# Scattering expert results home inside the block turns, with layer 0's blocks one turn earlier

**Profile.** How to read it: one execution, slowest core, us unless ns; L and a number is a source line. 1 busy time by engine, 2 the same in 40 slices (tenths; PEclk the granted TensorE clock), 3 DMA queues, 4 the chain that set the end, 5 groups by cost and what they waited for, 6 DMA issues and landing times.

```text
span 1879.8 us, 43262 instructions
## 1 busy us (share of the span) xinstructions
PE 1576.0 (84%) x12679; PEld 1003.4 (53%) x12679; DVE 1199.9 (64%) x3418; ACT 765.7 (41%) x1715; POOL 405.2 (22%) x520
## 2 busy tenths in 40 slices
PE   5378799999788669999984688888897799999998
PEld 4123566666423558878773255555553355555554
DVE  6756455655778576666674456665667577777774
ACT  1033344455344323333330255555554144444444
POOL 2466000100457111111133400000007200000000
PEclk9577899999989679999985689999999599999999
DMA  8122565666222000000001323434331111111110
GB/s 248 49 79 69 178 195 178 182 204 180 77 65 61 1 1 1 0 0 0 0 1 38 103 80 109 123 123 123 109 93 56 39 44 47 45 45 45 45 45 10
DMA packets 136539, 145.10 MB, mean 77 GB/s; under 512 B 15176, under 2 KB 118400, under 8 KB 136192
## 3 DMA queue, kind: packets, MB, share of 16 engines
q1 hardware_dynamic: 104192, 106.20, 18.8%
q10 hardware_dynamic: 26112, 25.17, 4.4%
q0 software_dynamic: 6144, 12.60, 2.2%
HBM read 104.65 MB, written 39.52 MB: 77 GB/s over the span
## 4 chain that ended last, share of the span: by engine, by line
PE 57%; DVE 21%; issue 10%; POOL 6%; DMA 3%; DVEq 1%; SPq 1%; ACT 1%; ACTq 0%; POOLq 0%
PE pO L709 8%; PE pH L603 6%; PE pY L611 6%; PE pT_ L577 5%; PE pH L509 5%; DVE X L1322 4%; DVE mx L1288 3%; PE pS L656 3%; PE pT_ L575 3%; PE pS L678 3%; PE pS L542 2%; POOL sorted_x L942 2%; DVE stk L1295 2%; PE pT_ L493 2%; POOL XN L960 2%
## 5 line engine op out<-in xcount | busy, mean ns | idle before, releaser
L823 ACT ACTIVATE pex<-pT_ 128x512 f32<-128x512 f32 (+1 forms) x768 | 428.3, 562 | 562.9 <-PE pT_ L577 317.7
L1288 DVE TENSOR_REDUCE mx<-pS 128x2 f32<-128x512 f32 x512 | 346.6, 689 | 121.8 <-PE pS L554 109.5
L577 PE MATMUL pT_<-stk 32*128 32x256 f16 x1024 | 199.6, 284 | 72.1 <-DVE mx L1288 32.9
L554 PE MATMUL pS<-stk 32*128 32x256 f16 x1024 | 209.7, 293 | 22.5 <-DVEq L1032 17.6
L709 PE MATMUL pO<-pex,va 128*9 128x256 f32 (+1 forms) x3072 | 199.6, 380 | 2.0 <-ACT pex L823 2.0
L816 ACT ACTIVATE wb<-pH,b 128x256 f32<-128x256 f32 x256 | 107.3, 470 | 189.4 <-PE pH L509 189.4
L910 POOL CAST qk<-qkf 128x512 f16<-128x512 f32 x48 | 29.6, 618 | 648.8 <-DVE qkf L1261 327.8
L577 PEld LDWEIGHTS pT_<-stk 32*128 32x128 f16 x1024 | 55.1, 93 | 193.9 <-issue 80.8
L509 PE MATMUL pH<-XT,w 128*128 (+1 forms) x512 | 134.1, 385 | 0.0
L603 PE MATMUL pH<-xsT,wb 128*128 128x128 f32 x888 | 131.8, 293 | 1.8 <-ACT hbs L794 1.8
L611 PE MATMUL pY<-wb,hbs 128*128 128x128 f32 x888 | 125.3, 284 | 2.2 <-DVE ysb L1309 2.2
(11 more groups left out here) (191 smaller groups left out, 2800.5 us busy)
## 6 DMA issues: line engine op xcount, KB each, us to landing
wb<-in_w SPq DMA_DIRECT2D x111, 514.0 KB, 3.8
stk<-packed_qk ACTq DMA_DIRECT2D x96, 256.0 KB, 2.7
packed_qk<-qk SPq DMA_DIRECT2D x144, 128.0 KB, 2.1
xsb<-sorted_x SPq DMA_DIRECT2D x111, 64.0 KB, 3.3
sorted_y<-ysb SPq DMA_DIRECT2D x111, 64.0 KB, 3.0
sorted_x<-wb SPq DMA_DIRECT2D x3, 1536.0 KB, 12.8
X<-in_x SPq DMA_DIRECT2D x4, 512.0 KB, 5.8
w<-in_w SPq DMA_DIRECT2D x2, 1024.0 KB, 7.5
```

The costliest lines, as they stand in the source:

```text
L554: return pe.matmul(bank[:, part * T:(part + 1) * T], stk[rows, side, j, part * P:(part + 1) * P], stk[rows, side, j, T:2 * T], start=True, ...
L577: return pe.matmul(bank[:, part * T:(part + 1) * T], key, stk[rows, side, j, 0:T], start=True, stop=True)
L823: act.activation(pex[:, k % 8, 0:n], bank[:, 0:n], ACT.Exp).then_inc(s("T_free"), 1)
L1288: ins = dve.tensor_reduce(mx[:, :, j, col], bank.rearrange("p (c n) -> p c n", c=2), AX.X, ALU.max)
```

**Starting point.**

| what | us |
|---|---|
| three runs | 1875.08, 1877.98, 1882.16 (median 1877.98) |
| the profiled execution | 1881.61, span 1879.8 |
| TensorE busy | 1576.0 (84%) |
| VectorE busy | 1199.9 (64%) |
| ScalarE busy | 765.7 (41%) |
| GpSimd busy | 405.2 (22%) |
| mean granted TensorE clock | 0.905 of full |

**Reference program.**

```python
xn = layernorm(x); x = x + attn0(xn) + moe0(xn)   # 16 heads, RoPE; 8 experts of 512, top 2, capacity 1280
xn = layernorm(x); x = x + scan1(xn) + moe1(xn)   # linear recurrence; 15 experts, top 3, and a shared one
xn = layernorm(x); x = x + attn2(xn) + moe2(xn)   # 16 heads, RoPE; 8 experts of 512, top 1
xn = layernorm(x); x = x + attn3(xn) + ffn3(xn)   # 16 heads, ALiBi, causal; dense gated 384
```

**Modification.**

- The sorted rows get a 129th element: where the row's result belongs in `home_y` (1 + token for the first choice, 1 + 4096 + token for the second; unused places carry a row of their own behind those). The vector copies it beside the result, and GpSimd scatters the 128 result rows home right behind each Y. The store to `sorted_y` and the 96 indirect gathers go; plain loads of four tiles each take their place.
- A place of the ring is loaded again only when the result scattered from it has landed (`homed`), and SyncE issues that load two blocks later in its order (`HOME_LAG`). The rings keep their sizes.
- Layer 0's blocks run in turns 2 to 9; its 64 scatters into `sorted_x` are 8, 18, 19, 19 in turns -2 to 1, all first choices ahead of all second ones, with a wait between them. Layer 2's 32 are 6, 13, 13 in turns -2 to 0.
- The search for the capacity moves from turns 1 to 10 to turns 2 to 11. The adding up is spread over turns 11 to 15 in layer 0, and from turn 14, head 6, in layer 2.
- The vector's first memset (`wb`) goes; `sorted_x`, now one tensor a layer, is filled from a constant in DRAM.

```diff
-BLOCK_TURNS = {0: range(3, 11), 2: range(1, 14)}
-SCATTERS = {0: {-2: 6, -1: 13, 0: 15, 1: 15, 2: 15}, 2: {-2: 16, -1: 16}}
-SEARCH_TURNS = range(1, 11)
-GATHER_FROM = {0: (11, 0), 2: (14, 2)}
-COMBINE_FROM = {0: 12, 2: 15}
+BLOCK_TURNS = {0: range(2, 10), 2: range(1, 14)}
+SCATTERS = {0: {-2: 8, -1: 18, 0: 19, 1: 19}, 2: {-2: 6, -1: 13, 0: 13}}
+SEARCH_TURNS = range(2, 12)
+COMBINE_FROM = {0: (11, 0), 2: (14, 6)}
+HOME_LOADS = {0: {11: range(0, 6), 14: range(6, 8)}, 2: {14: range(0, 8)}}
+HOMES_A_LOAD = 4
+HOME_LAG = 2
...
 # GpSimd
+                        if kind == "Y" and l in SORTED:
+                            place_ = place_in(turn, k)[0]
+                            pool.wait_ge(s("Y_free"), PRIMED + turn.use("Y") + local + 1)
+                            settle(pool, sem("pool_settled"))
+                            pool.indirect_dma_start(
+                                YH, bass.IndirectOffsetOnAxis(ap=home[:, place_:place_ + 1], axis=0),
+                                ysb[:, place_, :], None).then_inc(sem(f"homed{place_}"), 16)
...
+                        if choice == 1 and t == 0:
+                            pool.wait_ge(sem("sorted_out"), 16 * NT)
+                            chain.link(pool.tensor_copy(XN[:, :, P], homef[:, 1, :]))
...
 # VectorE
-            dve.memset(wb[:, :, :], 0.0).then_inc(sem("zeroed"), 1)
...
-                        dve.wait_ge(sem(f"ys_out{place_}"), PRIMED - 16 + tokens_in(turn, nth))
+                        dve.tensor_copy(home[:, place_:place_ + 1], xsb[:, place_, P:P + 1])
                         dve.tensor_copy(ysb[:, place_, :], yb[:, 0:P]).then_inc(s("Y_free"), 1)
...
 # SyncE
-                        sp.wait_ge(s("Y_full"), PRIMED + done)
-                        if turn.loop is not None or per * turn.n - first + k + ring < BLOCKS[l]:
-                            load(l, place_, next_)
-                        store(l, place_, this)
+                    elif kind == "Y" and l in SORTED and k >= HOME_LAG:
+                        refill(turn, k - HOME_LAG)
...
+                for k in range(max(0, nb - HOME_LAG), nb):
+                    refill(turn, k)
...
+            def refill(turn, k):
+                l = turn.layer
+                ring, per = IN_FLIGHT[l], BLOCKS_A_TURN[l]
+                first = per * BLOCK_TURNS[l][0]
+                if turn.loop is None and per * turn.n - first + k + ring >= BLOCKS[l]:
+                    return
+                place_, nth = place_in(turn, k)
+                sp.wait_ge(sem(f"homed{place_}"), tokens_in(turn, nth))
+                load(l, place_, turn.count(per, k + ring - first))
```

More of the change, by code:

```diff
@@ L40 @@
 SEARCH_BITS = 30
-SHARED_SIGNALS = ("ys_out0", "ys_out1", "ys_out2", "ys_out3", "ys_out4", "ys_out5", "stats", "rstd", "xn_ready", "turned", "xts_ready",
+SHARED_SIGNALS = ("stats", "rstd", "xn_ready", "turned", "xts_ready",
                   "logits", "logits_copied", "shifted", "exp_logits", "gates", "counted", "summed")
@@ L63 @@
 MAXBLOCKS = max(BLOCKS.values())
+HOMES = 1 + max(TOPK[l] for l in SORTED) * NT * P
 ZEROED_BLOCKS = 24
 BLOCKS_A_TURN = {0: 9, 2: 3}
-BLOCK_TURNS = {0: range(3, 11), 2: range(1, 14)}
-SCATTERS = {0: {-2: 6, -1: 13, 0: 15, 1: 15, 2: 15}, 2: {-2: 16, -1: 16}}
-SEARCH_STEPS, SEARCHES_A_TURN = 5, 3
-SEARCH_TURNS = range(1, 11)
-CAPACITY_TURN = 11
-GATHER_FROM = {0: (11, 0), 2: (14, 2)}
-GATHERS_A_HEAD = {0: {11: 1, 12: 1, 13: 1, 14: 1, 15: 1}, 2: {14: 3, 15: 4}}
-COMBINE_FROM = {0: 12, 2: 15}
-GATHERS = 8
+BLOCK_TURNS = {0: range(2, 10), 2: range(1, 14)}
+SCATTERS = {0: {-2: 8, -1: 18, 0: 19, 1: 19}, 2: {-2: 6, -1: 13, 0: 13}}
+SEARCH_STEPS, SEARCHES_A_TURN, MARKS_A_SEARCH = 5, 3, 6
+SEARCH_TURNS = range(2, 12)
+CAPACITY_TURN = 12
+COMBINE_FROM = {0: (11, 0), 2: (14, 6)}
+HOME_LOADS = {0: {11: range(0, 6), 14: range(6, 8)}, 2: {14: range(0, 8)}}
+HOMES_A_LOAD = 4
+HOME_LAG = 2
 WROW = 2 * FF + NF
@@ L112 @@
 Y_BANKS = {0: 1, 1: 2, 2: 1, 3: 1}
-LOOPS = {0: (3, 11), 1: (2, 14), 2: (2, 14), 3: (2, 14)}
+LOOPS = {0: (2, 10), 1: (2, 14), 2: (2, 14), 3: (2, 14)}
 PROJECT_AT, VALUES_AT = 6, 8
@@ L266, in enter, with pad @@
         self.n = 0
+    def pad(self, n):
+        self.eng.sem_inc(self.sem, n)
+        self.n += n
     def leave(self):
@@ L296, in build @@
         XT = sb("XT", [P, B * T])
-        XN = sb("XN", [P, NT, P])
+        XT_tiles = XT[:, :].rearrange("p (t e) -> p t e", e=P)
+        XN = sb("XN", [P, NT, P + 1])
         wb = sb("wb", [P, RING_IN, WROW])
         wb2 = sb("wb2", [1, RING_IN, P])
-        xsb = sb("xsb", [P, RING_IN, P])
+        xsb = sb("xsb", [P, RING_IN, P + 1])
+        home = sb("home", [P, RING_IN], U32)
+        homef = sb("homef", [P, 2, NT])
         xsT = sb("xsT", [P, RING3, P])
@@ L318, in build @@
         blockno = sb("blockno", [P, MAXBLOCKS])
-        XS = nc.dram_tensor("sorted_x", [MAXBLOCKS * P, P], F32, kind="Internal").ap()
+        XS = {l: nc.dram_tensor(f"sorted_x{l}", [BLOCKS[l] * P, P + 1], F32, kind="Internal").ap() for l in SORTED}
         QK = nc.dram_tensor("packed_qk", [P, PARTS, 2 * T], F16, kind="Internal").ap()
-        YS = nc.dram_tensor("sorted_y", [MAXBLOCKS * P, P], F32, kind="Internal").ap()
+        YH = nc.dram_tensor("home_y", [HOMES + MAXBLOCKS * P, P], F32, kind="Internal").ap()
         wr = {l: sb(f"wr_{l}", [P, EXPERTS[l]]) for l in EXPERTS}
@@ L414, in build @@
             "ld_id": [(ident[:, :], d["c_ident"])],
+            "ld_home": [(homef[:, :, :], d["c_home"])],
             "ld_0": [(wr[0][:, :], d["wr0"]), (wq0[:, :, :], d["wq0"]), (bq0[:, :], d["bq0"]),
@@ L458, in expert_in, with homes_in @@
             return rounds * 16 if turn.layer == 0 else rounds * 32 + 16 * before_in
-        def fetched(l, t):
-            return 16 * TOPK[l] * (t // GATHERS + 1) + (0 if l == 0 else 16 * TOPK[0] * NT // GATHERS)
+        def homes_in(l):
+            return 16 * sum(TOPK[m] for m in SORTED if m <= l)
         def used_at(turn, kind, k):
@@ L484, in turned @@
                     for u in range(4):
-                        ins = pe.transpose(pS[:, g % 2, u * P:(u + 1) * P], XN[:, 4 * g + u, :], ident[:, :])
+                        ins = pe.transpose(pS[:, g % 2, u * P:(u + 1) * P], XN[:, 4 * g + u, 0:P], ident[:, :])
                     ins.then_inc(sem("turned"), 1)
@@ L635, in take_turn @@
                         pe.wait_ge(sem(f"xs_in{place_}"), tokens_in(turn, nth))
-                        pe.transpose(pH[:, local % 2, 0:P], xsb[:, place_, :], ident[:, :]).then_inc(s("H_full"), 1)
+                        pe.transpose(pH[:, local % 2, 0:P], xsb[:, place_, 0:P], ident[:, :]).then_inc(s("H_full"), 1)
                     elif kind == "G":
@@ L889, in take_turn @@
                     sorts = SCATTERS[l].get(turn.n, 0) if l in SORTED and turn.loop is None else 0
[L890 to L893, removed]
                     for kind, k, local in turn.steps:
-                        if kind == ("S" if turn.n < 0 else "D") and k < sorts and turn.n > -2:
-                            scatter(1)
+                        if kind == ("S" if turn.n < 0 else "D") and sorts and turn.n > -2:
+                            scatter(sorts * (k + 1) // H - sorts * k // H)
                         if kind == "P" and k == 1:
@@ L915, in take_turn @@
                                 halves = halves[1:]
-                        if kind == "D":
-                            if gathers_now and (turn.n, k) >= GATHER_FROM[l]:
-                                gather(gathers_now)
+                        if kind == "Y" and l in SORTED:
[5 more added lines that the diff above has]
+                                ysb[:, place_, :], None).then_inc(sem(f"homed{place_}"), 16)
                         elif kind == "Z":
@@ L931, in take_turn @@
                         if l == 0:
-                            pool.wait_ge(sem("places_zeroed"), 16 * -(-MAXBLOCKS // ZEROED_BLOCKS))
+                            pool.wait_ge(sem("places_zeroed"),
+                                         16 * sum(-(-BLOCKS[m] // ZEROED_BLOCKS) for m in SORTED))
                         pool.wait_ge(sem("places_ready"), 1 + SORTED.index(l))
@@ L935, in take_turn @@
                     split.leave()
-                scatters = [(t, choice) for t in range(NT) for choice in range(TOPK.get(l, 0))]
+                scatters = [(t, choice) for choice in range(TOPK.get(l, 0)) for t in range(NT)]
                 def scatter(n):
                     for t, choice in scatters[:n]:
-                        pool.indirect_dma_start(XS, bass.IndirectOffsetOnAxis(ap=slot[:, choice, t:t + 1], axis=0),
+                        if choice == 1 and t == 0:
+                            pool.wait_ge(sem("sorted_out"), 16 * NT)
+                            chain.link(pool.tensor_copy(XN[:, :, P], homef[:, 1, :]))
+                        pool.indirect_dma_start(XS[l], bass.IndirectOffsetOnAxis(ap=slot[:, choice, t:t + 1], axis=0),
```

(51 more changed lines are left out.)

**Estimate beforehand.** TensorE was taken to bound the block turns, with layer 2's wait for tokens on the path. The terms summed as 1878 + 42 - 10 - 4 - 4 + 3 - 2 = 1903 us, range 1872 to 1930.

**After the run.** The edit cost 6.5% of the run time.

The changed kernel took 2003.44 us (median; 1998.25 to 2008.52), the kernel before 1880.07 us on the same chip. The ratio is 1.0655 with a 95% interval of 1.0629 to 1.0682. That is slower, as forecast, but by about 123 us where 25 were forecast, and far outside the range of 1872 to 1930.

What follows compares the result with a forecast made beforehand.

Steps and rivals of the forecast that it cites:

- Layer 2's wait: Layer 2, turns 2 to 13: tokens come 5 to 6 us late at the middle block's transpose; +42 us net.
- the taking back: Layer 2's block turns: TensorE's idle share recovers 1 to 2.5 us of each wait, leaving 3.5 us net a turn.
- a ring of six leaves about four block times, so nothing there: Layer 0's block turns: the ring has enough slack for the later reload, so no cost was expected.
- Fewer scatters ahead of layer 2's first casts, less the later sorting: Start of layer 2's blocks: fewer scatters save 15 us, later sorting of tokens costs some 5; -10 us.
- The end of layer 2 without gathers: End of layer 2: gathers no longer hold it up, but the vector's normalising still follows; -4 us.
- The memset: Start of the kernel: the memset of 5.20 us leads the chain, so dropping it gains; -4 us.
- Layer 0's scatters squeezed into one turn fewer: Layer 0 before its blocks: squeezed scatters with a 4.6 us landing, against a later turn without blocks; about +3 us.
- The spread adding up: Adding up of results, spread over later turns: a gain of 2 us.
- The other side: Layer 2's wait swallowed by attention pipeline slack, or landing under 2 us: only gains stay, about 1864 us; no separate chance given.

**Why the prediction was wrong.**

**The main cause.** The changed kernel loads a place of the ring again only when the result scattered from it has landed in DRAM, and a block or two later in SyncE's order. With the reload put back at the block's Y, the landing awaited three blocks later and larger rings for results and addresses, and all else of the change kept, the kernel took 1918.8 us where the changed one would take about 1997 us on that chip (before: 1874.4 us): 78 of 123 us. Another 14 to 22 us came from the place of VectorE's loop: with 83 empty instructions ahead of it the kernel took 1982.9 us, and with both edits 1897.3 us. With both, 23 us above the kernel before remain.

**Layer 2's wait: the mechanism was right, the size too small.** The forecast said that the middle block's transpose would wait 5 to 6 us for its tokens in every turn, that idle time of TensorE would take back 1 to 2.5 us, and that twelve turns would cost 42 us. The waits were 3.4 to 5.2 us, in most turns 4.2 to 4.5, as a scatter home took 3.2 us to land there (median), where up to 4.6 had been allowed for it; and yet twelve turns cost 67.4 us, 5.6 each. The step that failed is the taking back. Over ten turns TensorE's idle time grew by 4.2 us a turn, the whole wait. The idle time scattered between dependent matmuls was not a store from which the wait could be paid: TensorE takes its steps in order, and the other engines ran dry with it (VectorE waited 75.6 us for TensorE's scores in these ten turns, against 32.1 us in eleven turns before). On top came 1.5 us a turn of matmuls at the lower clock (0.88 against 0.97), which the sum had no term for.

**Layer 0: the step "a ring of six leaves about four block times, so nothing there" failed.** It cost 51.2 us in seven turns. The step weighed the latency of one reload against the ring and left out two things. The order: with a lag of two blocks (`HOME_LAG = 2`) the third block's reload stood behind the pack of queries and keys, which waits for GpSimd, and the ninth block's tokens came 2.5 to 2.9 us late. With a lag of one block and nothing else changed, the seven turns fell by 21 us. Here too the clock came on top: over six of the turns the same 1894 matmuls were busy 18.4 us longer, at 0.92 and not 1.00 of full speed. The code: the loop of layer 0 was moved from turns 3 to 10 to turns 2 to 9, and VectorE's body came to lie at its instruction 307 and not 390. At each of three jumps back VectorE then stood still for 3.4 to 5.5 us while instructions were fetched. A turn with such a jump took 46 to 49 us, one without 41. With the body back at 390, by the 83 empty instructions alone, the fetches and the idle times were gone, and the seven turns took 18.9 us less. The Trainium skill, page "Runtime: NRT & Kernel Launch", section "Instruction fetch mechanics", says that a taken branch whose target isn't in the window of instructions held on chip forces a fetch before execution goes on. The trace agrees: idle time at the jump, and instruction packets with it (9 in 140 us, none with the padding).

**What the two costs make together.** The empty instructions alone take 18.9 us from the seven turns of layer 0, the early reload alone 29.3 us, both 51.3 us, which is all of it.

**Most of the gains came about as forecast, as far as they can be told apart.** Fewer scatters ahead of layer 2's first casts, less the later sorting: -7.4 us (forecast -10). The end of layer 2 without gathers: -4.5 us (forecast -4). The memset: the first projection starts 3.8 us earlier (forecast -4); that it is the memset was not tested alone. Layer 0's scatters squeezed into one turn fewer were forecast at +3; by turn 1 the 3.8 us are lost again and 2.1 more, about 6 in all. The spread adding up was forecast at -2, but the rest of layer 0 took 8.2 us more; with both edits 7.6 us of that are left, and their cause stays open.

**The range.** It was built around one loss and allowed it to be smaller or a little larger. A second loss from the same new wait in the other layer, and one from code placement, were not in it, so the direction was right and the size was not. The other side, in which the gains stay alone, was put at 1864 us; its own terms (-10, -4, -4, +3 and -2 from 1878) make 1861. Neither figure was near.

**What to carry to other kernels.**

Before a buffer's reload is made to wait for something further down, look at the smallest distance from its last use to its next one. If a transfer already fills it, give the result a ring of its own and wait for the landing several blocks later. Follow the queue that issues the reload in its program order too: a reload moved behind a step that waits for another engine inherits that wait. And when turns are moved into or out of a loop, look for idle time marked "issue" at the jumps back and for packets on the instruction queue inside the loop.

**What the runs showed of the hardware.**

- Whether a loop's instructions are fetched again at each jump depends on where the body lies, at the same length: 280 instructions from VectorE's instruction 307 on gave idle times of 3.4 to 5.5 us and 9 instruction packets in 140 us; 280 from 390 on gave no such idle time, and none or one packet in the same 140 us. Which offsets are bad was not tried beyond these two.
- A wait of about 4.3 us on TensorE, once a turn of layer 2, cost 5.6 us a turn. Ten turns of the same 2095 matmuls were busy 225.1 us at a granted clock of 0.97, 233.0 us at 0.94 with waits of 1.1 to 1.8 us, and 240.4 us at 0.88 with waits of about 4.3 us: shares of time at 1.2 and not 2.4 GHz.
- Nine indirect scatters of 64 KB a turn beside the reloads left layer 0's turns at 36.6 us, once nothing waited for their landing. From its issue to its landing such a scatter took 2.2 to 5.7 us there (median 4.1). The Trainium skill, page "DMA: Bandwidth & Descriptors", section "Anatomy of one DMA — SWDGE (gpsimd) path", puts most of a transfer's fixed time of about 2 us on the confirmation that the last byte is in the target memory; no run here separates that part.
- Left open: the 7.6 us behind layer 0's blocks and 2.7 us in layer 1 that stay with both edits.
